# A query product taken in two parts, three steps apart, in the cross attention of a decoder layer

**Trace summary.** One profiled execution on the slowest core, in us unless ns is written; L12 is line 12 of the kernel. 1 busy time (PEld: TensorE's weight loads), 2 busy tenths in 40 slices (PEclk: granted clock), 3 DMA queues, 4 the chain that ended last, 5 costly groups with the idle time before them and its releaser, 6 DMA issues.

```text
span 370.4 us, 5333 instructions; the slowest of 8 cores (368.5 to 370.4 us)
## 1 busy us (share of the span) xinstructions
PE 358.5 (97%) x1926; PEld 283.7 (77%) x1926; DVE 258.7 (70%) x458; ACT 172.3 (47%) x321; POOL 130.1 (35%) x145
## 2 busy tenths in 40 slices
PE   8799999999999999999999999999999999999994
PEld 8588888988888887676665675458888888887983
DVE  1685755474484749788999578545799987768654
ACT  3578324353233511476566425827064754556410
POOL 4247641200010008246998745125715200000160
PEclk9999999999999999999999999999999999999998
DMA  7970041410604642034443331042200000000014
GB/s 181 329 217 0 4 142 44 139 46 2 184 2 134 182 118 64 17 94 120 121 115 77 84 101 31 3 126 103 70 0 0 3 0 3 0 0 0 2 43 115
DMA packets 13372, 27.91 MB, mean 75 GB/s; under 512 B 2273, under 2 KB 5474, under 8 KB 12194
## 3 DMA queue, kind: packets, MB, share of 16 engines
q1 hardware_dynamic: 13266, 27.17, 25.6%
q0 software_dynamic: 80, 0.39, 0.3%
HBM read 19.04 MB, written 2.10 MB: 57 GB/s over the span
## 4 chain that ended last, share of the span: by engine, by line
PE 75%; DVE 13%; DMA 3%; ACT 3%; issue 2%; POOL 2%; SPq 0%; ACTq 0%; DVEq 0%; POOLq 0%
PE psum L356 46%; PE psum L592 12%; DVE cmx L1308 5%; PE psum L485 4%; PE psum L557 2%; DMA f_v<-in_s_wqk 2%; PE psum L516 2%; PE psum L535 2%; PE psum L364 2%; PE psum L545 2%; DVE zt L1229 1%; DMA f_expert<-in_expert_rows,row 1%; PE psum L375 1%; DVE v L1235 1%; POOL rstd L845 1%
## 5 line engine op out<-in xcount | busy, mean ns | idle before, releaser
L1308 DVE TENSOR_REDUCE cmx<-psum 128x2 f32<-128x512 f32 x64 | 42.2, 681 | 10.6 <-PE psum L516 10.4
L1050 ACT ACTIVATE f_v<-psum 128x512 f32<-128x512 f32 x64 | 34.7, 596 | 22.3 <-PE psum L535 22.3
L1361 DVE SCALAR_TENSOR_TENSOR f_zt<-psum,smalls,f_v 128x512 f32<-128x512 f32 x64 | 43.3, 742 | 0.0
L843 POOL TENSOR_SCALAR rstd<-mv 128x1 f32<-128x1 f32 x24 | 5.9, 246 | 103.2 <-DVE mv L1209 102.8
L870 POOL TENSOR_TENSOR f_pt<-f_v 128x512 f32<-128x512 f32 x24 | 31.3, 1311 | 18.1 <-ACT f_v L1050 9.1
L1075 ACT ACTIVATE f_zt<-f_zt 128x1024 f32<-128x1024 f32 x32 | 33.5, 1053 | 1.3 <-DVE f_zt L1361 1.3
L356 PE MATMUL psum<-zt,q 128*128 128x256 f32 (+2 forms) x192 | 34.1, 332 | 0.0
L1068 ACT ACTIVATE f_p<-psum,smalls 128x512 f32<-128x512 f32 x16 | 11.0, 690 | 49.4 <-PE psum L356 49.4
L516 PEld LDWEIGHTS psum<-keys,wv 97*128 97x128 f32 x128 | 22.0, 189 | 14.5 <-issue 10.0
L356 PEld LDWEIGHTS psum<-zt,q 128*128 128x128 f32 x192 | 29.6, 190 | 3.1
L516 PE MATMUL psum<-keys,wv 97*128 97x256 f32 x128 | 27.3, 299 | 1.7 <-DVE cmx L1308 1.7
(11 more groups left out here) (152 smaller groups left out, 707.0 us busy)
## 6 DMA issues: line engine op xcount, KB each, us to landing
f_cwq<-in_classes SPq DMA_DIRECT2D x4, 1024.0 KB, 6.8
xs<-in_x SPq DMA_DIRECT2D x8, 256.0 KB, 9.5
wv<-p SPq DMA_DIRECT2D x16, 128.0 KB, 2.5
wv<-inv SPq DMA_DIRECT2D x16, 128.0 KB, 2.5
f_v<-in_s_wqk SPq DMA_DIRECT2D x3, 512.0 KB, 8.5
f_wv<-in_s_wvT SPq DMA_DIRECT2D x1, 1024.0 KB, 12.0
cross_keys<-inv SPq DMA_DIRECT2D x4, 256.0 KB, 6.4
keys<-cross_keys SPq DMA_DIRECT2D x4, 256.0 KB, 3.3
```

The costliest lines, as they stand in the source:

```text
L1050: nc.scalar.activation(cpT[:, n % 2, j, c, :], stps[:, c, :], ACT.Exp, scale=cross_scale).then_inc(cp_done, 1)
L1308: nc.vector.tensor_reduce(cmx[:, k // 2 % 4, at:at + 2], sps[:, s, :].rearrange("p (a n) -> p a n", a=2), AX.X, ALU.max).then_inc(cmax_don ...
L1361: nc.vector.scalar_tensor_tensor(diff[:, u % 2, c, :], units.filled(dve, "rec", u, c), b2[:, e, c:c + 1], zf[:, blk, c, :], ALU.add, ALU.s ...
```

**Timings so far.**

| | before |
|---|---|
| median of 3 runs | 373.35 us (372.66 to 375.89) |
| time of the profiled execution | 372.34 us |
| its span on the slowest core | 370.4 us |
| TensorE (matmul) busy | 358.5 us, 97% |
| VectorE busy | 258.7 us, 70% |
| ScalarE busy | 172.3 us, 47% |
| GpSimd busy | 130.1 us, 35% |
| granted TensorE clock, all cores | 0.995 to 1.0 |
| chain that ended last | PE 75%, DVE 13%, DMA 3%, ACT 3%, issue 2%, POOL 2% |

**Computes.**

```python
x = x + attention(layernorm(x), Wq, bq, Wk, bk, Wv, bv)          # causal, one head of 512
x = x + cross(layernorm(x), ctx, ctx, mask, Wq, bq, Wk, bk, Wv, bv, Wo, bo)
x = x + ffn(layernorm(x), ...)                                    # 8 candidate experts, the best one per batch

def cross(query, key, value, ...):                                # x: (4, 1024, 512)
    q, k, v = (heads(y @ W + b) for ...)                          # 16 heads of 32
    scores = jnp.einsum('bhtd,bhsd->bhts', q, k) * SCALE
    scores = jnp.where((s_idx - h_idx) % 4 != 0, -jnp.inf, scores)   # head h sees each 4th key, from h % 4
    attn = jax.nn.softmax(scores, axis=-1)
    return merge(jnp.einsum('bhts,bhsd->bhtd', attn, v)) @ Wo + bo
```

**Change tried.** Query products 5, 6 and 7 are made in two parts: the first chunk (3 matmuls) at the end of steps 8, 12 and 16, and the other three chunks (9 matmuls) in steps 11, 15 and 19, where all 12 stood. One bank is held by the product from the first part to the last. While this goes on (steps 0 to 19) the rotation has banks 1 to 3 only, and the transposes of the maxima from pair 2 to pair 11 are taken in bank 0. Query product 3, which stood in steps 0, 1 and 2 with 3, 3 and 6 matmuls, now stands in steps 0 and 2 with 6 and 6. The other engines' programs are unchanged.

```diff
-        FIRST_QUERIES = {0: range(0, 1), 1: range(1, 2), 2: range(2, KC)}
+        FIRST_QUERIES = {0: range(0, 2), 2: range(2, KC)}
         QUERY_STEPS = {(n - 2) * GH - 1 if n > 3 else max(FIRST_QUERIES): n for n in range(3, NG)}
...
+        EARLY_QUERIES = {(n - 3) * GH: n for n in range(STRIDE + 1, NG)}
+        LAST_EARLY = (NG - 3) * GH
...
             def max_rows(p):
-                out = units.take(pe, "mx", p, split=True)
+                out = units.take(pe, "mx", p, split=True, banks=0 if 2 <= p and 2 * p - 3 < LAST_EARLY else None)
...
             queries(2)
+            units.banks = range(1, 4)
             for n in range(NG):
                 for j in range(GH):
                     k = n * GH + j
+                    if k == LAST_EARLY:
+                        units.banks = range(4)
                     if k + AHEAD < NH:
                         cross_scores(k + AHEAD, (0,))
                     scores_by_key(n, j)
...
                     if k in FIRST_QUERIES:
                         queries(3, FIRST_QUERIES[k])
                     elif k in QUERY_STEPS:
-                        queries(QUERY_STEPS[k])
+                        queries(QUERY_STEPS[k], range(QUERY_STEPS[k] > STRIDE, KC))
+                    elif k in EARLY_QUERIES:
+                        queries(EARLY_QUERIES[k], (0,))
```

**After the run.** Slower: a run takes 2.2% more time than it did.

The changed kernel took 381.76 us (median of 4 runs, 380.91 to 381.99) against 373.0 us of the kernel before (372.23 to 375.89): ratio 1.0223, 95% interval 1.0182 to 1.0265. It is slower by 2.2%, and the time lies above the forecast range.

The account below looks back on a forecast made before the run. The prediction took TensorE and VectorE as both nearly full (10.83 and 10.77 of 11 us). Bank waits of 1.2 and 1.1 us, slightly less for closed holes, added 2.3 us: 375.4 us, range 373.1 to 376.7.

Parts of the forecast that it names:

- Where the wait falls and how long it is: Steps 12 and 16: TensorE waits until VectorE has read products 5 and 6, losing 1.2 and 1.1 us.
- The sum is +2.3 us: Whole kernel: the bank waits of steps 12 and 16, slightly less for closed holes, add 2.3 us to the path.
- That the wait of product 3 in step 0 is given back by the emptier step 1: Steps 0 and 1: product 3 waits some tenths for the bank of product 2, and step 1 gives this back.
- That TensorE's small holes close where the early part fills them: First step of a group: three early matmuls, 0.75 us, fill TensorE's waits of 0.17 and 0.28 us for the maxima.

**Why the prediction was wrong.**

**The main cause is the wait for a bank in steps 12 and 16, with the clock that falls behind it.** Products 5, 6 and 7 take the same bank, and the early parts of 6 and 7 stand before VectorE has read the product ahead. These waits and the clock cost 4 to 5.5 us of the 8.8; the rest is a VectorE subtraction that took 6.40 us instead of 1.52 on the two slowest cores, and its place as a part of the change is open. With one turn of the rotation skipped, so that products 6 and 7 find a free bank, and no work moved, the loss went from 2.2% to none (ratio 0.999, 0.9963 to 1.0018; 0.9991 on another chip, where the changed kernel stood at 1.0144). The same two waits put into the kernel before cost 3.9 us by themselves (376.9 us).

*Where the wait falls and how long it is:* right. The prediction reckoned 1.2 and 1.1 us; on a core without the long subtraction and with a full clock the stretches that end with the two waits grew by 1.12 and 1.29 us. It named the bank, the reader and the two steps.

*"The sum is +2.3 us":* here it failed. The sum ended with the waits and took all that TensorE does behind them at the speed of before. It put two terms at nothing. On the slowest core, from step 4 to step 20, the two waits measured 2.4 us, the first of these terms 2.9 us and the second 4.9 us. The first alone takes the time out of the range: two profiled executions without the second took 377.2 and 377.4 us.

1. The clock. TensorE idles 1.9 us at each bank wait where there is no long subtraction, 0.2 to 0.3 us at the same place in the kernel before. Behind them the granted clock was lower: 0.50 over 3.2 us, a mean of 0.86 from step 16 to step 20 on a core where that stretch took 12.03 us instead of 10.54. Each such stretch cost about 1.5 us. In the three profiles of the changed kernel the second wait was followed by it on all 24 cores, the first on 11; the slowest core, which is the metric, had both waits and both clock stretches in each of the three. The page had a warning that was not weighed: its clock stood at 0.995 to 1.0, so the kernel ran with nearly nothing lost and had all of it to lose. The Trainium skill says in "TensorE: Matmul & The Clock Gate", under "What's actually happening", that a monitor of TensorE's activity passes either all clock pulses or half of them, 2.4 or 1.2 GHz. By that rule the 0.86 is a mixture of two levels; the 0.50 of the short window agrees, as that is the 1.2 GHz level.

2. The long subtraction. In the profiled run of the result two cores, 5 and 7, had it: a VectorE subtraction of two operands in SBUF that took 6.40 us instead of 1.52. GpSimd of the changed kernel on core 7 at that time:

```profile
182.05 1.30 POOL L878 TENSOR_TENSOR f_pt<-f_v 128x512 f32<-128x512 f32 x1
183.31 1.28 POOL L867 TENSOR_TENSOR xs<-xs,vec 128x512 f32<-128x512 f32 x1
184.54 1.26 POOL L878 TENSOR_TENSOR f_pt<-f_v 128x512 f32<-128x512 f32 x1
185.76 1.26 POOL L883 TENSOR_TENSOR zt<-f_pt,zt 128x512 fp32r<-128x512 f32 x1
186.98 1.26 POOL L867 TENSOR_TENSOR xs<-xs,vec 128x512 f32<-128x512 f32 x1
```

The subtraction started at 182.39 and ended at 188.79, 0.55 us after GpSimd's last instruction in the row (186.98 + 1.26 = 188.24). On core 5 it took 6.41 us and ended 0.55 us behind GpSimd's last instruction as well. In the kernel before, on core 7, GpSimd and VectorE stood like this:

```profile
181.26 1.29 POOL L870 TENSOR_TENSOR f_pt<-f_v 128x512 f32<-128x512 f32 x1
182.51 1.73 POOL L859 TENSOR_TENSOR xs<-xs,vec 128x512 f32<-128x512 f32 x1
```

```profile
181.57 1.53 DVE L1229 TENSOR_TENSOR zt<-f_zt,zt 128x512 fp32r<-128x512 f32 x1
```

There VectorE ended at 183.10, 0.55 us after the first of the two, and GpSimd's next took 1.73 us instead of 1.28: VectorE went in between. In the long case it got in only when GpSimd had run dry. With GpSimd's additions of a bias moved four steps forward, the subtraction two steps sooner took 5.2 us on every core, and again ended 0.55 us behind GpSimd's row; with them cut to one column it took 1.10 us on every core, and the kernel lost 1.1%. That GpSimd's unbroken run holds VectorE off is shown by the ten long cases and by their going where GpSimd's additions go; why VectorE is passed over on one core and let in on the next is not. The moment at which it asks does not tell the two apart: in the changed kernel it started 0.31 and 0.34 us behind the start of a GpSimd instruction on the two long cores and 0.31 to 0.32 us on the six others. The Trainium skill says in "SBUF — State Buffer", under "SBUF: two separate sides", that VectorE with two SBUF inputs and GpSimd share one pair of ports, as a lock held for a whole instruction. If the waiting engine came next after that, it would lose the rest of one instruction, and the trace agrees in the usual case: 1.53 us, of which 0.98 are the rest of GpSimd's. In the 6.40 us VectorE did not come next, but waited over five instructions.

Whether the change brings the long subtraction about is open. The kernel before and the one with the skipped turn showed it in none of their profiles, and no core of theirs stood above 373 us in the runs that the experiments' ratios are taken from. But it begins ahead of the first bank wait, where the changed kernel and the one with the skipped turn do the same in the same order, and on the one chip that is known to have run both neither had it.

*That the wait of product 3 in step 0 is given back by the emptier step 1:* missed by 0.4 us. From VectorE's read of product 2 to TensorE's wait in step 4 it was 163.67 − 154.59 = 9.08 us before (slowest core) and 163.79 − 154.29 = 9.50 us after.

*That TensorE's small holes close where the early part fills them:* right in sign, of no weight. With the skipped turn, from step 4's wait to step 20's took 205.00 − 163.38 = 41.62 us on the slowest core, against 42.44 before on core 4: 0.8 us won, of which step 0 takes half. What is left of the change's idea is about 0.4 us, less than the interval of the ratio.

**What to carry to other kernels.**

When buffers rotate, count takers per round against buffers: with as many takers as buffers each kind of result always lands on its own predecessor, and moving its first use earlier turns a free buffer into a wait. When a forecast contains a new idle time of TensorE in a stretch that runs at full clock, add the price of a stretch at half clock behind it for at least some cores, and take the slowest core's. Where VectorE has a subtraction of two SBUF operands in a stretch that GpSimd fills without gaps, its time is not bounded by one GpSimd instruction.

**What the runs showed of the hardware.**

TensorE's clock fell behind idle times of 1.4 to 2.0 us, but not behind each. In the kernel before with the two waits alone, 1.44 and mostly 1.68 us of idle time with dense work between them, it fell behind the second wait on six cores of eight (0.86, the stretch 11.94 to 12.02 us instead of 10.42 to 10.44 on the two others) and behind the first on one. In three profiles of the changed kernel, with 1.9 us each time on most cores, it fell behind the second on 24 cores of 24 and behind the first on 11; with GpSimd's additions moved forward it fell behind the second on four of eight. What decides it is not shown.

A VectorE instruction of 0.68 us (alone) took 1.5, 5.2 or 6.4 us beside the same kind of GpSimd instructions; in the cases read here it ended 0.54 to 0.56 us after a GpSimd instruction's end, that of the first or of the last of an unbroken row. In the four runs of the result core 7 stood at 378.6 to 380.0 us, and core 5 at 378.6 to 380.2 in three and 375.9 in one; the six others at 377.2 or less.
